# Reordering the attention loop of a fused attention and expert kernel: each pair's path to its token places one step earlier

### What is the reference?

```python
h = einsum('bsd,bdh->bsh', x, W[cat]) + b[cat]                 # chosen weights per batch
q, k, v = heads(h @ Wq.T + bq), heads(h @ Wk.T + bk), heads(h @ Wv.T + bv)   # 16 heads of 8
attn = softmax(causal((q @ Wq_lsr) @ (k @ Wk_lsr).T * 32**-0.5))
x1 = x + merge(attn @ v) @ Wo.T + bo
du = zX * lap_x(x1) + zY * lap_y(x1) + zR * x1 * (1 - x1)      # reflected edges
vals, idx = top_k(du @ Wg, 2); w = softmax(vals)
y = sum over the 2 chosen e: w_e * ((silu(du @ W1[e]) * (du @ W2[e])) @ W3[e])
out = x1 + y
```

### Which lines change?

The pair's chain is moved to other places of the engines' lists. du of pair 0 and 1 is made in step 8 and 12 between the two row maxima (before: after both); it is turned between the two halves of the turning of the probabilities of the same step, copied by ScalarE between the two halves of the exponentials, and scored at the end of the same step. Ranking, positions and places come in step 9 and 13 (before: 10 and 14). Normalising, projection and residual come in step 6, 10, 14 (before: 7, 11, 15). The tile choice and the first row table come in steps 14 and 15 (before: step 15 and after the loop). The turned inverses go into another part of PSUM, so they no longer share a copy with the turned du. After the loop the lists are reordered likewise, the first expert's projection comes ahead of turning the last pair's du, the 12 filler transposes there are gone, and one copy of probabilities goes from ScalarE to VectorE.

```diff
--- before.py
+++ after.py
...
         def uv_bank(t):
-            return ps_s[t % 2][:, 0:512]
+            return ps_s[(t + 1) % 2][:, 0:512]
...
         def inv_bank(u):
-            return (ps_u[:, 256:512], ps_u[:, 256:512], ps_u[:, 256:512], x_bank[:, 0:T], x_bank[:, T:2 * T])[u]
+            return ps_s[1][:, 768:896] if u == 4 else ps_t[:, 512:512 + T * UNIT[u][1]]
+        def inverse_step(u):
+            return (5, 9, 13, 15)[u]
         def invT_copied(u):
-            return u + 1
+            return (1, 3, 5, 6, 8)[u]
...
-            return (2, 3, 6, 7)[p]
+            return (2, 4, 7, 9)[p]
...
-            return n % 2 == 0 and n >= 6 or n == STEPS - 1
+            return n % 2 == 0 and n >= 6
...
             split_w12(1)
+            channel_terms(0)
             add_output_bias(1)
-            channel_terms(0)
             repeat_du(0)
+            carry_gates(0)
             split_w12(2)
-            carry_gates(0)
             split_w12(3)
...
-            def copy_duT_invT(p):
-                act.wait_ge(duT_mm, p + 1)
-                act.wait_ge(invT_mm, p + 2)
-                act.wait_ge(yT_cp, p + 1)
-                nc.scalar.activation(turned_sb[:, :, :], ps_u[:, :].rearrange("d (b s) -> d b s", b=4), ACT.Copy)\
-                    .then_inc(pair_cp, 1)
...
                     copy_q(1)
-                if n == 5:
-                    copy_invT(0)
                 if n == 6:
...
                 if n % 4 == 1 and n >= 9:
-                    copy_duT_invT((n - 9) // 4)
-                if n % 4 == 2 and n >= 10:
-                    tanh_gap((n - 10) // 4)
+                    tanh_gap((n - 9) // 4)
+                if n % 4 == 1 and n >= 5:
+                    copy_invT((n - 5) // 4)
+                if n == STEPS - 1:
+                    copy_invT(3)
                 exps(n, 0, QC)
-                if n % 4 == 3:
+                if n % 4 == 0 and n >= 8:
+                    copy_duT((n - 8) // 4)
+                if n % 4 == 3 and n < STEPS - 1:
                     spread_inverses((n - 3) // 2)
+                if n == STEPS - 2:
+                    spread_inverses(B - 2)
                 if n % 4 == 0 and n >= 4:
...
                 exps(n, QC, 2 * QC)
-            copy_invT(3)
             copy_probsT_half(STEPS - 2, 1)
+            copy_probsT_half(STEPS - 1, 0)
             spread_inverses(B - 1)
-            copy_probsT_half(STEPS - 1, 0)
-            copy_probsT_half(STEPS - 1, 1)
+            copy_duT(2)
             first_residual(3)
...
             repeat_du(2)
-            copy_duT(2)
+            round_x(0)
             first_residual(4)
+            tanh_gap(2)
+            round_x(1)
             repeat_du(3)
-            tanh_gap(2)
-            round_x(0)
-            round_x(1)
             copy_duT(3)
...
             for m in range(STEPS):
-                if m % 4 == 3 and m >= 7:
-                    norm_y((m - 7) // 4)
+                if m % 4 == 0 and m >= 8:
+                    diffuse_along((m - 8) // 4)
+                if m % 4 == 1 and m >= 9:
+                    rank_experts((m - 9) // 4)
+                if m == STEPS - 2:
+                    rate_tiles()
                 if m == STEPS - 1:
-                    rate_tiles()
-                if m % 4 == 2 and m >= 10:
-                    rank_experts((m - 10) // 4)
+                    choose_tiles()
+                    tabulate_first()
                 row_max(m, 0)
-                if m % 4 == 2 and m >= 10:
-                    find_places((m - 10) // 4)
+                if m % 4 == 0 and m >= 8:
+                    diffuse((m - 8) // 4)
+                if m % 4 == 2 and m >= 6:
+                    norm_y((m - 6) // 4)
                 row_max(m, 1)
...
                     late_keys()
-                if m % 4 == 3 and m >= 7:
-                    first_residual((m - 7) // 4)
+                if m % 4 == 1 and m >= 9:
+                    find_places((m - 9) // 4)
+                if m % 4 == 2:
+                    invert_sums((m - 2) // 2)
                 if m % 4 == 0 and m >= 4:
                     invert_sums((m - 4) // 2 + 1)
-                if m % 4 == 0 and m >= 8:
-                    diffuse_along((m - 8) // 4)
-                    diffuse((m - 8) // 4)
                 if m >= 2:
                     copy_probsT_half(m - 2, 0)
-                    if not second_half_by_act(m - 2):
-                        copy_probsT_half(m - 2, 1)
-                if m % 4 == 2:
-                    invert_sums((m - 2) // 2)
+                if m % 4 == 2 and m >= 6:
+                    first_residual((m - 6) // 4)
+                if m >= 2 and not second_half_by_act(m - 2):
+                    copy_probsT_half(m - 2, 1)
+            diffuse_along(2)
             copy_probsT_half(STEPS - 2, 0)
+            diffuse(2)
+            norm_y(3)
             invert_sums(B - 1)
-            choose_tiles()
-            norm_y(3)
-            tabulate_first()
-            diffuse_along(2)
-            diffuse(2)
+            count_first()
+            copy_probsT_half(STEPS - 1, 1)
+            what_first_leave()
             norm_y(4)
-            count_first()
+            rest_of_x(0)
+            rank_experts(2)
             diffuse_along(3)
             diffuse(3)
-            what_first_leave()
-            rank_experts(2)
-            rest_of_x(0)
+            find_places(2)
             diffuse_along(4)
             diffuse(4)
-            find_places(2)
             rest_of_x(1)
...
             gate_hidden(0)
+            rank_experts(3)
             rest_of_x(2)
...
                     rest_of_x(SECOND)
-                if t == 1:
-                    rank_experts(3)
                 silu(t)
...
-                    pe.wait_ge(pair_cp, invT_copied(0))
+                    pe.wait_ge(k_low, 2)
                 for b in range(HALF):
...
-            def transpose_probs(n):
+            def transpose_probs_half(n, i):
                 pe.wait_ge(exp_done, n + 1)
...
                     pe.wait_ge(k_high, 1)
-                for i in range(2):
-                    if n:
-                        pe.wait_ge(pT_cp[i], n)
-                    for c in range(QC * i, QC * i + QC):
-                        last = nc.tensor.transpose(ps_t[:, T * c:T * c + T], probs[:, n % 3, c, :], ident[:, :])
-                    last.then_inc(pT_done, 1)
+                else:
+                    pe.wait_ge(pT_cp[i], n)
+                for u in range(4):
+                    if i == 1 and n == inverse_step(u) - 2:
+                        pe.wait_ge(pair_cp, invT_copied(u))
+                for c in range(QC * i, QC * i + QC):
+                    last = nc.tensor.transpose(ps_t[:, T * c:T * c + T], probs[:, n % 3, c, :], ident[:, :])
+                last.then_inc(pT_done, 1)
...
-                    pe.wait_ge(pair_cp, invT_copied(3))
+                    pe.wait_ge(exp_done, STEPS)
+                else:
+                    pe.wait_ge(pT_cp[1], inverse_step(u) - 2)
                 for i, b in enumerate(range(batches(u).start, batches(u).stop)):
...
                 if g == 0:
-                    pe.wait_ge(pair_cp, invT_copied(4))
+                    pe.wait_ge(exp_done, STEPS - 1)
                 elif g == 1:
...
                     pe.wait_ge(lo_done, 4)
+                    pe.wait_ge(exp_done, STEPS)
+                if t == 1:
                     pe.wait_ge(du_done, 4)
-                if t == 1:
-                    pe.wait_ge(exp_done, STEPS)
                 if t >= 2:
...
                 if t == 0:
-                    pe.wait_ge(exp_done, STEPS)
+                    pe.wait_ge(pair_cp, invT_copied(4))
+                if t == 1:
                     pe.wait_ge(pT_cp[0], STEPS)
-                    pe.wait_ge(pT_cp[1], STEPS)
                 if t >= 2:
...
-            late_bank = ps_s[1][:, 768:1024]
...
                     pe.wait_ge(bias_done, 1)
-                if m == 6:
-                    project_v(1)
-                if m == 7:
-                    pe.wait_ge(v_cp, 2)
-                if m % 4 == 3 and m >= 7:
-                    if m > 7:
-                        pe.wait_ge(place_mul, (m - 7) // 4)
-                    project_out((m - 7) // 4)
-                if m % 4 == 1 and m >= 9:
-                    transpose_du((m - 9) // 4)
-                if m % 4 == 2 and m >= 10:
-                    if m == 10:
-                        pe.wait_ge(c_route, 13)
-                        pe.wait_ge(c_route_f, 1)
-                    positions((m - 10) // 4)
-                if m == 5:
-                    pe.wait_ge(k_low, 2)
-                if m % 4 == 1 and m >= 5:
-                    transpose_inverses((m - 5) // 4)
-                if m >= 2:
-                    transpose_probs(m - 2)
+                for u in range(4):
+                    if m == inverse_step(u):
+                        transpose_inverses(u)
                 if m >= 3:
```

(55 more changed lines are left out.)

### What does the profiler show before the change?

One profiled execution on the slowest core, in us unless ns is written; L12 is line 12 of the kernel. 1 busy time (PEld: TensorE's weight loads), 2 busy tenths in 40 slices (PEclk: granted clock), 3 DMA queues, 4 the chain that ended last, 5 costly groups with the idle time before them and its releaser, 6 DMA issues.

```text
span 137.6 us, 3592 instructions
## 1 busy us (share of the span) xinstructions
PE 120.5 (88%) x1035; PEld 84.2 (61%) x1035; DVE 96.5 (70%) x269; ACT 91.2 (66%) x383; POOL 94.4 (69%) x167
## 2 busy tenths in 40 slices
PE   5999999999999979999999999898799999995000
PEld 5978634446665646565687875676488877873000
DVE  4957568977886998699889869678366756782022
ACT  0240899999997988799997535655377766764000
POOL 6989895999942888873686638677757655567300
PEclk9999999999999999999999999999999999999955
DMA  2659999199989000011010224113644311511042
GB/s 69 164 165 260 243 221 286 50 363 472 279 272 345 25 0 5 0 39 43 22 58 5 46 56 116 39 63 86 166 98 120 90 39 40 161 44 38 0 152 79
DMA packets 13357, 16.57 MB, mean 120 GB/s; under 512 B 2196, under 2 KB 12056, under 8 KB 13241
## 3 DMA queue, kind: packets, MB, share of 16 engines
q1 hardware_dynamic: 10009, 13.27, 33.0%
q0 software_dynamic: 1632, 2.24, 6.6%
q10 hardware_dynamic: 1696, 0.82, 2.1%
HBM read 13.31 MB, written 9.59 MB: 166 GB/s over the span
## 4 chain that ended last, share of the span: by engine, by line
PE 44%; issue 14%; POOL 11%; SPq 9%; DVE 9%; DMA 7%; ACT 3%; POOLq 0%; DVEq 0%
POOL y_lines L664 10%; PE ps_s L1333 10%; PE ps_t L1346 8%; SPq L461 5%; PE ps_m L1364 5%; PE ps_u L1513 4%; SPq L465 4%; PE ps_s L1329 3%; DMA x_tiles<-sorted_du 3%; DMA w_nat<-y_lines 2%; ACT probs L772 2%; DVE probsT L913 2%; DMA y_lines<-xT,x_tiles 2%; PE ps_u L1381 1%; PE ps_u L1401 1%
## 5 line engine op out<-in xcount | busy, mean ns | idle before, releaser
L772 ACT ACTIVATE probs<-ps_s,neg_max 128x128 f32<-128x128 f32 x128 | 45.8, 422 | 3.9 <-DVE neg_max L905 3.9
L772 ACT ACTIVATION_READ_ACCUMULATOR probs<-ps_s,neg_max 128x1 f32 x128 | 32.6, 262 | 0.0
L664 POOL DMA_INDIRECT y_lines<-w_nat,x_tiles x24 | 23.8, 992 | 12.0 <-issue 8.3
L905 DVE TENSOR_REDUCE neg_max<-ps_s 128x4 f32<-128x512 f32 x32 | 20.7, 685 | 8.5 <-PE ps_s L1333 8.5
L657 POOL DMA_INDIRECT sorted_du<-pay,place_i x16 | 15.8, 987 | 7.5 <-issue 3.8
L1507 PE MATMUL ps_t<-w_sb,hiddenT 128*128 (+1 forms) x100 | 17.0, 292 | 2.0 <-ACT hiddenT L825 1.8
L1507 PEld LDWEIGHTS ps_t<-w_sb,hiddenT 128*128 128x128 f32 x100 | 13.4, 190 | 8.6 <-issue 6.5
L1333 PE MATMUL ps_s<-k_slot,qT 32*128 32x512 f32 x64 | 18.0, 640 | 0.0
L1346 PE MATMUL ps_t<-ident,probs 128*128 128x128 f32 x128 | 16.9, 275 | 0.0
L913 DVE COPY probsT<-ps_t 128x512 f32<-128x512 f32 x25 | 16.1, 678 | 0.6 <-PE ps_t L1346 0.6
L1346 PEld LDWEIGHTS ps_t<-ident,probs 128*128 128x128 f32 x128 | 14.2, 141 | 3.7 <-issue 2.0
(11 more groups left out here) (270 smaller groups left out, 251.0 us busy)
## 6 DMA issues: line engine op xcount, KB each, us to landing
sorted_du<-blank_rows SPq DMA_DIRECT2D x1, 5850.0 KB, 23.3
w_nat<-in_L_ffn_W_dram SPq DMA_DIRECT2D x2, 1024.0 KB, 9.0
x_tiles<-sorted_du SPq DMA_DIRECT2D x25, 65.0 KB, 2.0
w_nat<-y_lines SPq DMA_DIRECT2D x3, 256.0 KB, 2.9
x_nat<-in_x_dram SPq DMA_DIRECT2D x2, 256.0 KB, 3.5
cond_w_sb<-in_L_cond_W_dram SPq DMA_DIRECT2D x6, 64.0 KB, 2.6
y_lines<-w_nat,x_tiles POOLq DMA_INDIRECT x24
out_dram<-x_nat SPq DMA_DIRECT2D x3, 128.0 KB, 1.8
```

Of the source, the lines that this page charges most:

```text
L664: pool.indirect_dma_start(out=y_lines, out_offset=bass.IndirectOffsetOnAxis(ap=x_tile(t)[:, D:D + 1].bitcast(I32), axis=0), in_=y_tile(t), ...
L772: last = nc.scalar.activation(probs[:, n % 3, i, :], ps_s[z][:, T * i:T * i + T], ACT.Exp, bias=neg_max[:, z, i:i + 1], accum_out=row_sum[ ...
L905: nc.vector.tensor_reduce(neg_max[:, n % 2, QC * i:QC * i + QC], s_bank(n, i).rearrange("i (c j) -> i c j", c=QC), AX, ALU.max, negate=True)\
```

### How fast was the old version?

| | before |
|---|---|
| median of 3 runs | 140.63 us (140.61 to 141.5) |
| the profiled execution: its time, its span | 139.33 us, 137.6 us |
| busy: TensorE, weight load | 120.5 us (88%), 84.2 us (61%) |
| busy: VectorE, ScalarE, GpSimd | 96.5 us (70%), 91.2 us (66%), 94.4 us (69%) |
| chain that ended last: TensorE, issue, GpSimd | 44%, 14%, 11% |
| chain that ended last: SyncE's queue, VectorE, DMA | 9%, 9%, 7% |

### Did it help?

Slower: a run takes 2.0% more time than it did.

| | before | after |
|---|---|---|
| median of 4 runs each, same chip | 141.06 us (140.61 to 141.66) | 145.91 us (143.76 to 149.47) |
| ratio | | 1.0199, interval 1.0113 to 1.0286 |
| the profiled execution: its time, its span | 139.33, 137.6 us | 143.76, 142.0 us |

The spans of the two traces lie 4.4 us apart: the profiled execution of before, at 139.33 us, was quicker than all four runs in the table.

What follows compares the result with a forecast made beforehand. The end was bound by the release of tiles 8 and later, needing row numbers and sends of pairs 2 and 3. Places of pair 2 coming about 2.2 us sooner should pass to the end: 138.5 us, between 135.8 and 141.0.

Steps and rivals of the forecast that it cites:

- the first row table: Written at 74.05 us before the change; forecast to come forward by about a step of the loop, with tiles 0 to 7 in place.
- the attention loop: TensorE nearly full there, 53.87 us busy of 55; taken as unchanged, with perhaps a few tenths of cost to TensorE.
- the second row table: Written behind tile 3, after the loop; forecast to come 3 to 5 us sooner.
- way to the other side: Engines waiting at list heads, 1 us in each of steps 8, 9, 12, 13, plus table work: 142.2 us; over 1% slower: 0.17.
- The gate: Second gate behind the loop: release of tiles 8 and later, first load at 94.03 us; the end moves with it.
- the sends of pair 2: Sent with pair 3's from 80.98 to 91.8 us; pair 2's places forecast 1.5 to 2.5 us sooner, passing to the end.
- the same 10.8: The eight sends of pairs 2 and 3, behind the loop, were to take 10.8 us as before.
- The projection at 99.46 us: Behind the loop, taken as tile 8's first projection, with the remaining 17 tiles following steadily to the last return at 126.64.

### Why was the prediction wrong?

- **The loop does not stay as it was; this is the step that failed.** The prediction took the attention loop as unchanged but for a few tenths. It ended 4.88 us later (TensorE's last weighing of values 74.90 before, 79.78 after), and the second row table, for which the loads of tiles 8 and later wait, came 4.45 us later; 3 to 5 us sooner was forecast. The main cause that is shown, for half of the loss, is work that holds up VectorE ahead of row maxima, on which ScalarE's exponentials and then TensorE wait: the first row table (1.39 us) and a wait for GpSimd's late terms (0.82 us). ScalarE's total wait for row maxima grew from 3.9 to 7.5 us; with both put right it was 4.6.
- **The first row table, ahead of the last row maxima.** Put behind them, with the late GpSimd terms already mended, it gave back 1.39 us at the second row table, and the median fell from 143.47 to 141.71 us. The prediction named this table work only in its way to the other side. By the traces its price came from a collision: two operations on 8 numbers took 0.92 and 1.18 us beside GpSimd's arithmetic and 0.16 and 0.15 us without it. In a kernel with the table behind the maxima too, but with the scoring of du one step later, GpSimd's arithmetic fell on the first of them again: it took 1.12 us, and the last weighing came 9.73 us behind the last scores instead of 8.50. In the kernel before, the same table put ahead of the maxima left the time as it was (ratio 0.9992): GpSimd was then issuing sends and the two operations stayed short, and the 0.77 us that the loop lost came back behind it (0.71). The Trainium skill, page "SBUF — State Buffer", section "Who interferes with whom", has VectorE and GpSimd share a port pair as an exclusive lock, for tensor_scalar in a two-port mode and for operations with two inputs in SBUF beside a GpSimd instruction that reads SBUF; the trace agrees in the times, as the two operations of the changed kernel end within 0.02 us of GpSimd's, and does not show the mode.
- **GpSimd's gates of pair 0, ahead of a quarter of the weight splitting.** The prediction looked at GpSimd's sends and not at what the reordering does to its arithmetic. GpSimd stood 3.09 us for the gates, its terms of pair 1 came late, and VectorE waited 1.25 us for them ahead of the row maxima of step 12. With only the gates put back, step 12 took 4.61 us instead of 5.47 and the second row table came 0.82 us sooner.
- **The sum of the causes.** 0.82 and 1.39 are 2.21 of the 4.45 us. With both put right the kernel still took 1.0201 times the time of before on its chip (1.0112 to 1.0290). Of the other 2.24 us, 1.85 are there at the scores of the last step. That turning, copying and scoring du in one step costs it was tried and not confirmed: with the scoring in the next step, the scores of steps 8 to 15 took 27.56 us against 27.78, and 26.06 before. The cause of this half stays open. Two rivals were not run. Every changed kernel that was tried kept the last part of du between the two row maxima of steps 8 and 12: with both put right, the maxima of step 12 end 1.85 us behind the end of the scores, and before it was 1.33. And the turning of du of pair 2 stayed ahead of the last two weighings. By the traces, projection and residual of pair 2 now stand in step 14 instead of 15, and what follows did not become shorter for it (7.68 us from the last scores to the last weighing before, 8.50 with both put right).
- **The gate was named rightly, its terms were not.** The end did move with the release of tile 8 (4.5 us each). But the prediction had the sends of pair 2 decide, 1.5 to 2.5 us sooner. Their first send came 3.83 us later (80.98 to 84.81); counted from the last weighing it was 1.05 us sooner (6.08 to 5.03). The eight sends of pairs 2 and 3 took 11.56 us and not the same 10.8, so the last one gained only 0.3 us on the end of the loop. The load of tile 8 went out right behind the row numbers, and SyncE's queue waited for the second row table in both kernels (5.0 us before, 10.8 after). That table follows the end of the loop by 14.05 us before and 13.62 us after, so a sooner path of pairs 0 and 1 has little to give there.
- **The first row table came 0.85 us sooner, not a step of the loop.** Its write ended at 74.20 before and 73.35 after, in a loop that ran late.
- **A row was misread.** The projection at 99.46 us was called the first of tile 8. It was that of tile 9; tile 8 was projected at 97.57 before and 102.47 after. From there to the last return it is about the same in both (29.1 and 28.7 us), so the sum does not hang on this.
- **The way to the other side was named**, waits at the heads of the lists and table work ahead of the last row maxima, with a time of 142.2 us; it was set aside in the sum, and its size was too small against 143.76 us of the profiled execution. Its 1 us in each of steps 8, 9, 12 and 13 was not what was found: step 8 grew by 1.67 us and step 12 by 2.48, step 13 by 0.14, and step 9 became 0.19 shorter.

### What carries over to other kernels?

Work moved forward in an in-order list is free only if its inputs are there when the list gets to it, as the 1.25 us of VectorE here show; ahead of the operation that feeds the busiest chain, read for every input who writes it and when, on GpSimd too. Before a path is brought forward, see what the end really waits for: here it was the end of the loop, which the earlier path made later. Small VectorE operations that stand on the critical path at a time when GpSimd computes are worth a look: here two of them lasted 2.10 us instead of 0.31.

### What did the runs show of the hardware?

- An operation of VectorE on 1x8 numbers can last as long as GpSimd's arithmetic beside it, over two of its instructions: 1.18 us instead of 0.15, from 72.17 to 73.35, while GpSimd's two ran from 72.09 to 73.33. Beside indirect sends, in the kernel before with its table moved ahead, the same operation took 0.15 us.
- Short stands of TensorE came ahead of a fall of its clock to half: with only the row table put behind the maxima, TensorE stood 1.39 and 0.42 us in step 12, and the stretch from 62 to 75 us ran at a granted clock of 0.50. In the second trace of the changed kernel it stood the same 1.39 and 0.42 us there, and the clock from 62 to 75 us was 1.00, so the stands alone don't decide it.
